# Splitting w_up in half rows behind eight tiles, and pacing GpSimd's weight loads by the tiles done

## The chip, the cores and the metric

One core of a Trainium2 chip. The time is device microseconds from the start to the end of the program on that core. TensorE (PE) does matmuls and loads their weights, VectorE (DVE) and ScalarE (ACT) do elementwise work, GpSimd (POOL) and SyncE (SP) here only issue DMAs; ACT issues some DMAs too.

## The reference, cut to what matters

`x` is 128 sequences of 32 rows of 512 values. Layer 0 sends each sequence through one of eight 512x512 matrices (chosen by a token), then through a base matrix with low-rank additions, and adds the result to `x`. Layer 1 is a gated feed-forward net of width 1376 with one of 16 low-rank adapters for each sequence, followed by a base matrix with four gated low-rank experts, and a residual.

```python
x = x + L0_ffn(L0_cond(x, weight, token_a))        # 512 -> 512 -> 512
gate = x @ W_gate.T + lora(x, A_gate[id], B_gate[id])
up   = x @ W_up.T   + lora(x, A_up[id],   B_up[id])
act  = silu(gate) * up                             # 1376 wide
down = act @ W_down.T + lora(act, A_down[id], B_down[id])
x = x + (down @ W.T + b + mixture_of_lora(down))
```

## The kernel before

Every float32 operand of a matmul is split into a high part (fp32r, written by ACT with a copy) and a low part (the operand less its high part, written by DVE), and a product is three matmuls: high by high, high by low, low by high. A helper `three` (L614 to L616) issues them.

The program has four stages. First, weights are combined: `w_down` with the last matrix of layer 1 (the "w2" table), and each of the eight adapters of layer 0 with its base matrix, into `c_hi` and `c_lo`. Second, the *apply* stage turns `x` into `x1`: the sequences are sorted by adapter into tiles of 128 rows, and each of the 34 tiles that these inputs give is 12 matmuls of 128x512 against its adapter's matrix (`apply`, L709). Third, there is a short passage in which the last `x1` tiles are stored and the first ones of the next stage are loaded and transposed. Fourth, 16 groups of 256 rows go through layer 1 (L767, L824 and others).

In the passage, SP's list waits for `xl` of the last tile before it loads the first adapters (L548), for the last tile's evacuation (L551) and for all stores of `x1` (L554); ACT and DVE split `w_gate` once they are through with the tiles (L1042, L1439).

The change is in the apply stage. Its loop is written out on each engine, and each engine does its own list in order:

- SP loads tile t of `x` into one of five buffers `xs` (four DMAs of 64 KB, L521).
- ACT copies it to `xh` (`split_x`, two buffers; it waits until PE is done with the tile before the last), then issues the store of a finished tile `x1o` to `x1_sorted` (`store_x1`, L998, 256 KB).
- DVE first moves the finished tile t from its PSUM bank to `x1o` and adds the bias (`evac_x1`, L1400). `x1o` has two buffers, so this waits for the landing of the store of tile t-2. Then it writes `xl` of tile t+2 (`split_x`, in helper `lo`, L1185).
- PE waits for `xl` of its tile, and for the evacuation of the tile two before it.

Beside this, the two large tables of layer 1 are fetched. `w_up` and `w_gate` have four rows each (a row is 128 x 1376 float32, 688 KB), which GpSimd loads into four buffers `stage` (L1625). The rows of `w_up` are split into `wu_hi` and `wu_lo` within the apply stage: the first ten tiles are written out ("peeled"), and behind tiles 2, 4, 6 and 8 ACT and DVE each split one whole row (`split_weights`, two instructions a row and engine, of 96 and 1280 columns: the row's first 96 columns lie apart from the rest). The rows of `w_gate` use the same four buffers, and are split after the last tile, as the tables of the first stage occupy their place until then.

GpSimd's queue before, in full:

```python
pool.wait_ge(tile_done, 1)
for n in range(KC):                     # KC = 4
    if n > 1:
        pool.wait_ge(stage_hi, n - 1)
    load(n, "w_up")
for n in range(KC):
    pool.wait_ge(stage_hi, n + 1)
    pool.wait_ge(stage_lo, n + 1)
    if n > 0:
        pool.wait_ge(stage_loaded[n - 1], 32)
    load(n, "w_gate")
```

`tile_done` counts the tiles that PE has finished, `stage_hi` and `stage_lo` the rows split by ACT and by DVE; `stage_loaded[n]` reaches 32 when row n of `w_gate` has landed.

Of the kernel before, what the change touches and what calls it, by code (L numbers as in the profile page):

```python
# [32 lines left out]
P = 128  # L33
NB, SEQ, D = 128, 32, 512
NA, NE, R40 = 8, 3, 40
F, NC2, R = 1376, 16, 16
# [3 lines left out]
KC = D // P  # L40
FB = (F + P - 1) // P
FW = [F - P * (FB - 1)] + [P] * (FB - 1)
FO = [sum(FW[:f]) for f in range(FB + 1)]
FX = FB * P
# [92 lines left out]
def adaln_ffn_program(nc, d, out):  # L137
    ctx = ExitStack()
    with ctx:
        def sem(name):  # L140
            return ctx.enter_context(nc.semaphore(name))
# [90 lines left out]
        wu_hi = Y.place("wu_hi", [P, KC, FX], F32R)  # L232
        wu_lo = Y.place("wu_lo", [P, KC, FX], F32R)
# [78 lines left out]
        xh_ready, xl_ready, tile_done, x1_ready = (sem(n) for n in ("xh_ready", "xl_ready", "tile_done", "x1_ready"))  # L312
        x1_stored = [sem(f"x1_stored{k}") for k in range(2)]
        stage_loaded = [sem(f"stage_loaded{k}") for k in range(4)]
        w2_loaded = [sem(f"w2_loaded{k}") for k in range(2)]
        stage_hi, stage_lo = sem("stage_hi"), sem("stage_lo")
        x1_loaded = [sem(f"x1_loaded{k}") for k in range(2)]
        agu_loaded, b2_loaded = sem("agu_loaded"), sem("b2_loaded")
        ad_loaded = [sem(f"ad_loaded{k}") for k in range(2)]
# [37 lines left out]
        def spans(table, c):  # L357

            return (table[:, c, 0:FW[0]], slice(0, FW[0])), (table[:, c, P:FX], slice(FW[0], F))

        def tails(tables, agu):

            rows = agu[:, :, :].rearrange("p b (c q r) -> p q c b r", c=KC, q=2)
            return [(t[:, :, FW[0]:P].rearrange("p c (s r) -> p c s r", s=2), rows[:, q, :, 4:6, :]) for q, t in enumerate(tables)]
# [15 lines left out]
        def slot(n):  # L380

            if n < ST_W:
                return stage[n % KC], stage_loaded[n % KC], n // KC + 1
            f = n - ST_W
            return w2_stage[f % 2], w2_loaded[f % 2], f // 2 + 1
# [525 lines left out]
        def _(act):  # L911
            def copy(dst, src):
                return act.activation(dst, src, ACT.Copy)  # L913
# [30 lines left out]
            for f in range(FB + 2):  # L944
# [8 lines left out]
                dst = w2_dram[f, 0:w, :] if f < FB else b2_dram[(f - FB) * P:(f - FB + 1) * P, :]  # L953
# [17 lines left out]
            def split_x(t, i, turns):  # L971

                act.wait_ge(xs_loaded[i % XS], 16 * SPT * (turns + i // XS + 1))
                wait(act, tile_done, t - 1)
                copy(xh[i % 2][:, :, :].rearrange("p c (j s) -> p c j s", j=SPT), xs[i % XS][:, :, :, :].rearrange("p j c s -> p c j s"))\
                    .then_inc(xh_ready, 1)
# [19 lines left out]
            def store_x1(t, k):  # L996
                act.wait_ge(x1_ready, t + 1)
                act.dma_start(x1_sorted[bass.ds(t * P, P), :] if not isinstance(t, int) else x1_sorted[t * P:(t + 1) * P, :],  # L998
                              x1o[k][:, :]).then_inc(x1_stored[k], 16)
# [11 lines left out]
            def split_weights(n, table):  # L1011
                src, loaded, turn = slot(n)
                act.wait_ge(loaded, 16 * turn)
                act.wait_ge(stage_hi, n)
                for dst, cols in spans(table, n % KC):
                    last = copy(dst, src[:, cols])
                last.then_inc(stage_hi, 1)

            def tiles_and_next(n, t, turns):
                for i in range(n):  # L1020
                    split_x(t + i + 2, i + 2, turns)
                    store_x1(t + i, i % 2)


            for t in range(ST_PEELED):
                split_x(t + 2, t + 2, 0)
                store_x1(t, t % 2)
                if t in (2, 4, 6, 8):
                    split_weights(t // 2 - 1, wu_hi)
            with act.Fori(ST_PEELED // LT, (2 * NPAIR - 2) // LT) as it:  # L1030
                tiles_and_next(LT, it * LT, it * (LT // XS))
            for p in range(NPAIR - 1, NT // 2 - 1):
                with act.If(pairs > p + 1):
                    for k in range(2):
                        t = 2 * p + k
# [139 lines left out]
        def _(dve):  # L1175
# [8 lines left out]
            def lo(dst, src, hi):  # L1184
                return dve.tensor_tensor(dst, src, hi.bitcast(F32), ALU.subtract)  # L1185
# [168 lines left out]
            def split_x(t, i):  # L1354

                dve.wait_ge(xh_ready, t + 1)
                lo(xl[i % 2][:, :, :].rearrange("p c (j s) -> p c j s", j=SPT), xs[i % XS][:, :, :, :].rearrange("p j c s -> p c j s"),
                   xh[i % 2][:, :, :].rearrange("p c (j s) -> p c j s", j=SPT)).then_inc(xl_ready, 1)
# [38 lines left out]
            def evac_x1(t, k, stored):  # L1397
                dve.wait_ge(tile_done, t + 1)
                wait(dve, x1_stored[k], stored)
                dve.tensor_tensor(x1o[k][:, :], bank[k][:, :], bias0[:, :], ALU.add).then_inc(x1_ready, 1)  # L1400
# [17 lines left out]
            def split_weights(n, table, his):  # L1418
                dve.wait_ge(stage_hi, n + 1)
                dve.wait_ge(stage_lo, n)  # L1420
                for (dst, cols), (hi, _) in zip(spans(table, n % KC), spans(his, n % KC)):
                    last = lo(dst, slot(n)[0][:, cols], hi)
                last.then_inc(stage_lo, 1)

            for t in range(ST_PEELED):
                evac_x1(t, t % 2, t // 2 * 16)
                split_x(t + 2, t + 2)
                if t in (2, 4, 6, 8):
                    split_weights(t // 2 - 1, wu_lo, wu_hi)
            with dve.Fori(ST_PEELED // LT, (2 * NPAIR - 2) // LT) as it:  # L1430
                tiles_and_next(it * LT, 0, LT)
            for p in range(NPAIR - 1, NT // 2 - 1):
# [17 lines left out]
            def split_agu(g):  # L1450
                dve.reg_load(dve_pair, is_pair[0:1, bass.ds(g, 1)])
                with dve.If_eq(dve_pair, 0):
                    dve.wait_ge(tail_hi_ready, g + 1)
                    if not isinstance(g, int) or g > 1:
                        dve.wait_ge(mix_done, 2 * g - 2)
                    lo(agu_lo[:, :, :, :], agu[:, :, :].rearrange("p b (q r) -> p q b r", r=R), agu_hi[:, :, :, :])
                dve.wait_ge(tail_hi_ready, g + 1)
                for (dst, rows), (hi, _) in zip(tails((wg_lo, wu_lo), agu), tails((wg_hi, wu_hi), agu)):
                    last = lo(dst, rows, hi)
                last.then_inc(tail_lo_ready, 1)  # L1460

                dve.tensor_tensor(mask[:, :].rearrange("p (j s) -> p j s", j=GB),
                                  key_at[:, bass.ds(g * GB, GB)].rearrange("p (j s) -> p j s", s=1).to_broadcast([P, GB, SEQ]),
                                  key_slot[:, bass.ds(g, 1)].rearrange("p (j s) -> p j s", s=1).to_broadcast([P, GB, SEQ]),
                                  ALU.is_equal).then_inc(mask_ready, 1)
# [154 lines left out]
        @block.gpsimd  # L1620
        def _(pool):
            pool.wait_ge(tile_done, 1)

            def load(n, src):
                pool.dma_start(stage[n][:, :], d[src][:, n, :]).then_inc(stage_loaded[n], 16)  # L1625

            for n in range(KC):
                if n > 1:
                    pool.wait_ge(stage_hi, n - 1)
                load(n, "w_up")  # L1630
            for n in range(KC):
                pool.wait_ge(stage_hi, n + 1)
                pool.wait_ge(stage_lo, n + 1)
                if n > 0:
                    pool.wait_ge(stage_loaded[n - 1], 32)
                load(n, "w_gate")
# [59 lines left out]
```

## Time and profile before

| | |
|---|---|
| time, median of 3 runs | 1135.76 us (1135.48 to 1136.03) |
| the profiled execution's own time | 1141.04 us, of which its span is 1139.1 us |
| mean granted TensorE clock | 0.982 |
| PE busy in the span | 1089.6 us (96%) |
| DVE, ACT busy | 552.1 us (48%), 454.0 us (40%) |
| apply stage, first matmul to last | 117.9 to 222.7 us |
| first matmul of layer 1 | 240.9 us |

The profile is one execution. Times within it are counted from the start of its span. The span is shorter than the execution's own time by what lies before its first and after its last instruction.

### The profile page before, as it was taken

Reading aid. Unit: us, or ns where it says so; the run is one execution under the profiler, and the core shown is the slowest. Engines: PE = TensorE matmul, PEld = TensorE weight load, DVE = VectorE, ACT = ScalarE, POOL = GpSimd, SP = SyncE. Lnnn points to the kernel's source line nnn. Section 1 sums busy time; section 2 is a strip of 40 time slices with the busy share of each in tenths; the row PEclk is TensorE's granted clock in tenths of the full one; section 3 lists DMA queues with packets and bytes.
Section 4 is the critical chain, followed back from the end, with each engine's and each line's share of the span. In section 5 each row is a group of like instructions: output and inputs, shape, how many; then the busy total and the mean of one; then the engine's idle time right before and its main releaser. Section 6 shows DMA issues by size and latency. Waiting matters only on the chain.

```text
span 1139.1 us, 26314 instructions
## 1 busy us (share of the span) xinstructions
PE 1089.6 (96%) x7996; PEld 1048.2 (92%) x7997; DVE 552.1 (48%) x1591; ACT 454.0 (40%) x1262; POOL 4.6 (0%) x12
## 2 busy tenths in 40 slices
PE   6999889867999999999999999999999999999996
PEld 6788668657999999999999999999999999999996
DVE  5465454453554544544454545454535453545453
ACT  3333222242443444444444444343525353434342
POOL 0000000000000000000000000000000000000000
PEclk9999899978999999999999999999999999999998
DMA  8432595443333232223222322232322232232311
GB/s 290 164 114 81 166 281 186 150 112 94 91 87 78 76 76 73 72 81 79 74 68 76 75 79 72 74 83 62 89 65 79 63 81 74 71 79 73 77 32 29
DMA packets 118610, 109.03 MB, mean 96 GB/s; under 512 B 53650, under 2 KB 89746, under 8 KB 117566
## 3 DMA queue, kind: packets, MB, share of 16 engines
q1 hardware_dynamic: 110382, 88.61, 28.4%
q10 hardware_dynamic: 6928, 12.76, 3.0%
q0 software_dynamic: 1152, 5.64, 1.8%
q8 instruction: 99, 1.62, 0.6%
q14 instruction: 49, 0.40, 0.1%
HBM read 86.05 MB, written 20.88 MB: 94 GB/s over the span
## 4 chain that ended last, share of the span: by engine, by line
PE 89%; SPq 4%; DMA 3%; issue 2%; DVE 1%; ACT 1%; DVEq 0%; ACTq 0%
PE bank L767 43%; PE bank L824 25%; PE bank L614 4%; PE bank L616 4%; PE bank L615 4%; PE bank L799 4%; DMA bdn<-in_b_down 1%; DMA x_sorted<-x1o 1%; PE bank L737 1%; SPq L413 1%; PE bank L858 1%; PE bank L859 1%; SPq L403 1%; SPq L421 1%; SPq L440 1%
## 5 line engine op out<-in xcount | busy, mean ns | idle before, releaser
L767 PE MATMUL bank<-xt_hi,wg_hi 128*128 128x256 f32 x704 | 200.0, 284 | 3.0 <-DVE wu_lo L1185 1.9
L1589 DVE TENSOR_TENSOR sg<-sg,bank 128x256 f32<-128x256 f32 (+1 forms) x176 | 73.7, 419 | 264.4 <-ACT sg L1141 264.4
L767 PE MATMUL bank<-xt_hi,wu_lo 128*128 128x256 f32 x704 | 199.8, 284 | 0.0
L767 PE MATMUL bank<-xt_hi,wu_hi 128*128 128x256 f32 x704 | 199.8, 284 | 0.0
L767 PE MATMUL bank<-xt_lo,wg_hi 128*128 128x256 f32 x704 | 199.8, 284 | 0.0
L767 PE MATMUL bank<-xt_lo,wu_hi 128*128 128x256 f32 x704 | 199.7, 284 | 0.0
L767 PE MATMUL bank<-xt_hi,wg_lo 128*128 128x256 f32 x704 | 199.7, 284 | 0.0
L1141 ACT ACTIVATE sg<-bank 128x256 f32<-128x256 f32 (+1 forms) x176 | 67.3, 382 | 309.7 <-PE bank L799 309.7
L824 PE MATMUL bank<-w_hi,act_hi 128*128 128x274 f32 (+1 forms) x704 | 158.1, 306 | 0.0
L824 PE MATMUL bank<-w_hi,act_lo 128*128 128x274 f32 (+1 forms) x704 | 152.3, 298 | 0.0
L824 PE MATMUL bank<-w_lo,act_hi 128*128 128x274 f32 (+1 forms) x704 | 151.8, 297 | 0.0
L767 PEld LDWEIGHTS bank<-xt_hi,wg_hi 128*128 128x128 f32 x704 | 135.2, 192 | 3.5 <-issue 2.3
L767 PEld LDWEIGHTS bank<-xt_hi,wu_lo 128*128 128x128 f32 x704 | 135.5, 192 | 0.0
L767 PEld LDWEIGHTS bank<-xt_hi,wu_hi 128*128 128x128 f32 x704 | 135.5, 192 | 0.0
L767 PEld LDWEIGHTS bank<-xt_lo,wu_hi 128*128 128x128 f32 x704 | 135.5, 192 | 0.0
L767 PEld LDWEIGHTS bank<-xt_hi,wg_lo 128*128 128x128 f32 x704 | 135.0, 192 | 0.0
L767 PEld LDWEIGHTS bank<-xt_lo,wg_hi 128*128 128x128 f32 x704 | 135.0, 192 | 0.0
L824 PEld LDWEIGHTS bank<-w_hi,act_hi 128*128 128x128 f32 (+1 forms) x704 | 113.8, 191 | 1.3
L824 PEld LDWEIGHTS bank<-w_lo,act_hi 128*128 128x128 f32 (+1 forms) x704 | 114.7, 190 | 0.0
L824 PEld LDWEIGHTS bank<-w_hi,act_lo 128*128 128x128 f32 (+1 forms) x704 | 114.4, 190 | 0.0
L913 ACT ACTIVATE act_hi<-sg 128x256 fp32r<-128x256 f32 (+1 forms) x176 | 73.6, 418 | 71.0 <-DVE sg L1589 71.0
L1489 DVE SCALAR_TENSOR_TENSOR b_x<-b_hi,b_sign,bst 128x256 fp32r<-128x256 f32 (+1 forms) x176 | 83.7, 475 | 21.3 <-ACT b_hi L913 19.5
(216 smaller groups left out, 1589.0 us busy)
## 6 DMA issues: line engine op xcount, KB each, us to landing
bst<-in_b_gu SPq DMA_DIRECT2D x128, 92.0 KB, 3.0
bst<-in_b_gu SPq DMA_DIRECT2D x128, 80.0 KB, 2.7
xs<-in_x SPq DMA_DIRECT2D x136, 64.0 KB, 2.1
x_sorted<-x1o ACTq DMA_DIRECT2D x34, 256.0 KB, 2.4
agu<-in_a_gu SPq DMA_DIRECT2D x128, 64.0 KB, 1.9
xo<-x_sorted SPq DMA_DIRECT2D x128, 64.0 KB, 1.8
out<-xo SPq DMA_DIRECT2D x124, 64.0 KB, 1.6
ad<-in_a_down SPq DMA_DIRECT2D x128, 48.0 KB, 1.8
```

The costliest lines, as they stand in the source:

```text
L403: sp.dma_start(agu[:, j, :], d["a_gu"][loras[j]]).then_inc(agu_loaded, 16)
L413: sp.dma_start(bst[h][j * R:(j + 1) * R, :, :], d["b_gu"][loras[j]][:, :, c0:c0 + FHC[h]])\
L614: pe.matmul(dst, lhs[0], rhs[0], start=start, stop=False)
L615: pe.matmul(dst, lhs[0], rhs[1], start=False, stop=False)
L616: return pe.matmul(dst, lhs[1], rhs[0], start=False, stop=stop)
L767: return pe.matmul(dst[:, q * GT:(q + 1) * GT], w[k][:, c, cols], (xt_hi, xt_lo)[m][:, c, :], start=(at == 0), stop=False, skip_group_chec ...
L799: last = pe.matmul(dst[0:FW[f], q * GT:(q + 1) * GT], b[0:rows, q, 0:FW[f]], t[0:rows, q, :], start=False, stop=(q == 1 and n == len(terms ...
L824: last = pe.matmul(bank[2 * u + h][:, a:b], lhs, table[0:w, f, c0 + a:c0 + b], start=(f == 0 and table is w2_hi and lhs is a_hi), stop=(f ...
L913: return act.activation(dst, src, ACT.Copy)
L1141: act.activation(sg[k][0:FW[f], :], gu_bank[k][0:FW[f], 0:GT], ACT.Silu).then_inc(silu_done, 1)
L1489: dve.scalar_tensor_tensor(b_x[k][:, :, 0:FW[f]], b_hi[k][:, :, 0:FW[f]].bitcast(F32), b_sign[:, bass.ds(g, 1)], bst[h][:, :, c0:c0 + FW[f ...
L1589: dve.tensor_tensor(s, s, gu_bank[k][0:FW[f], GT:2 * GT], ALU.mult).then_inc(mul_done, 1)
```

## The change

A row of `w_up` is no longer split whole behind every second tile. Each row is split in two halves, of 96 + 512 and of 768 columns, behind tiles 2 to 9: the first half of row 0 behind tile 2, its second half behind tile 3, and so on to row 3 behind tiles 8 and 9. A new semaphore `first_half_hi` tells DVE that ACT has written a first half; `stage_hi` and `stage_lo` still count whole rows. ACT and DVE have three instructions a row in place of two.

GpSimd's loads get waits on `tile_done`. Row n of `w_up` is loaded when 2n+1 tiles are done (1, 3, 5, 7); before, rows 0 and 1 were loaded together after one tile, and rows 2 and 3 when row 0 and row 1 were split by ACT. Row n of `w_gate` waits for 4n+10 tiles (10, 14, 18, 22) on top of what it waited for before.

```diff
+        def half_spans(table, c, h):
+            middle = 5
+            if h == 0:
+                return (table[:, c, 0:FW[0]], slice(0, FW[0])), (table[:, c, P:middle * P], slice(FW[0], FO[middle]))
+            return ((table[:, c, middle * P:FX], slice(FO[middle], F)),)
...
+            def split_half(n, h, table):                       # ACT
+                src, loaded, turn = slot(n)
+                if h == 0:
+                    act.wait_ge(loaded, 16 * turn)
+                    act.wait_ge(stage_hi, n)
+                for dst, cols in half_spans(table, n % KC, h):
+                    last = copy(dst, src[:, cols])
+                last.then_inc(first_half_hi if h == 0 else stage_hi, 1)
...
-                if t in (2, 4, 6, 8):
-                    split_weights(t // 2 - 1, wu_hi)
+                if 2 <= t < 2 + 2 * KC:
+                    split_half((t - 2) // 2, t % 2, wu_hi)
...
+            def split_half(n, h, table, his):                  # DVE
+                if h == 0:
+                    dve.wait_ge(first_half_hi, n + 1)
+                    dve.wait_ge(stage_lo, n)
+                else:
+                    dve.wait_ge(stage_hi, n + 1)
+                for (dst, cols), (hi, _) in zip(half_spans(table, n % KC, h), half_spans(his, n % KC, h)):
+                    last = lo(dst, slot(n)[0][:, cols], hi)
+                if h == 1:
+                    last.then_inc(stage_lo, 1)
...
-                if t in (2, 4, 6, 8):
-                    split_weights(t // 2 - 1, wu_lo, wu_hi)
+                if 2 <= t < 2 + 2 * KC:
+                    split_half((t - 2) // 2, t % 2, wu_lo, wu_hi)
...
             for n in range(KC):                                # GpSimd
-                if n > 1:
-                    pool.wait_ge(stage_hi, n - 1)
+                if n > 0:
+                    pool.wait_ge(tile_done, 2 * n + 1)
                 load(n, "w_up")
             for n in range(KC):
+                pool.wait_ge(tile_done, 2 * KC + 4 * n + 2)
                 pool.wait_ge(stage_hi, n + 1)
                 pool.wait_ge(stage_lo, n + 1)
```

## Rows read from the trace of the kernel before

**Rows 1.** Busy time by stretch (start:end in us, length, engines' busy us, granted clock, DMA share)

```profile
117.90:128.80 10.90, 10.90 (x49) 8.76 (x48) 4.25 (x7) 2.49 (x4) 1.19 (x2) 1.00 0.57 175
128.80:137.90 9.10, 5.67 (x15) 4.14 (x14) 4.15 (x6) 1.96 (x3) 0.53 (x1) 0.64 0.61 204
137.90:164.50 26.60, 23.25 (x98) 17.73 (x96) 15.69 (x23) 9.57 (x15) 2.64 (x5) 0.99 0.90 265
164.50:222.70 58.20, 56.81 (x249) 46.69 (x250) 27.02 (x41) 12.46 (x20) 0.00 (x0) 1.00 0.56 182
240.90:1135.00 894.10, 880.40 (x6989) 874.74 (x6988) 428.51 (x1355) 376.97 (x1142) 0.00 (x0) 0.99 0.28 74
```

**Rows 2.** ACT in order of time: start us, length us, instruction, idle before it

```profile
144.40 0.35 ACTq L998 DMA_DIRECT2D x_sorted<-x1o  x1
144.84 1.45 ACT L913 ACTIVATE wu_hi<-stage 128x96 fp32r<-128x96 f32 x2 [0.48 <-DVE x1o L1400]
...
150.17 0.34 ACTq L998 DMA_DIRECT2D x_sorted<-x1o  x1
...
174.63 0.63 ACT L913 ACTIVATE xh<-xs 128x512 fp32r<-128x512 f32 x1 [2.09 <-PE bank L616]
...
177.35 0.63 ACT L913 ACTIVATE xh<-xs 128x512 fp32r<-128x512 f32 x1 [2.09 <-PE bank L616]
```

**Rows 3.** PE in order of time: first matmuls of tiles, and one in between

```profile
132.61 0.79 PE L614 MATMUL bank<-c_hi,xh 128*128 x1 [3.43 <-DVE xl L1185]
...
133.62 0.63 PE L616 MATMUL bank<-c_hi,xl 128*128 x1
...
157.48 0.49 PE L614 MATMUL bank<-c_hi,xh 128*128 x1 [0.88 <-DVE xl L1185]
...
164.43 0.49 PE L614 MATMUL bank<-c_hi,xh 128*128 x1 [1.22 <-DVE xl L1185]
...
168.85 0.49 PE L614 MATMUL bank<-c_hi,xh 128*128 x1 [1.39 <-issue]
```

**Rows 4.** Chain that ended last, 112 to 160 us: start us, length us, what

```profile
122.65 8.06 DMA x_sorted<-x1o
```

**Rows 5.** GpSimd in order of time: issues of weight loads

```profile
121.16 1.19 POOL L1625 DMA_DIRECT2D stage<-in_w_up  x2 [120.72 <-PE bank L616]
134.08 0.53 POOL L1625 DMA_DIRECT2D stage<-in_w_up  x1 [11.74 <-ACT wu_hi L913]
...
149.17 0.53 POOL L1625 DMA_DIRECT2D stage<-in_w_gate  x1 [7.08 <-DMA stage<-in_w_gate]
```

**Rows 6.** DVE in order of time: evacuations, and one whole row's low part

```profile
143.67 0.69 DVE L1400 TENSOR_TENSOR x1o<-bank,bias 128x512 f32<-128x512 f32 x1
...
146.32 1.66 DVE L1185 TENSOR_TENSOR wu_lo<-stage,wu_hi 128x96 fp32r<-128x96 f32 x2 [1.24 <-ACT wu_hi L913]
...
156.05 0.69 DVE L1400 TENSOR_TENSOR x1o<-bank,bias 128x512 f32<-128x512 f32 x1 [1.01 <-DMA x_sorted<-x1o]
```

**Rows 7.** Instructions on tile stage: count, min/median/max ns, first and last start, shapes

```profile
L913 ACT ACTIVATE wu_hi<-stage x8: 283/770/1260, 132.3 to 152.1; 128x96 fp32r<-128x96 f32 x4, 128x1280 fp32r<-128x1280 f32 x4
L1185 DVE TENSOR_TENSOR wu_lo<-stage,wu_hi x8: 257/872/1485, 133.8 to 153.6; 128x96 fp32r<-128x96 f32 x4, 128x1280 fp32r<-128x1280 f32 x4
```

**Rows 8.** DMA queues, 169 to 209 us: packets, MB, share of 16 engines

```profile
q1 hardware_dynamic: 8641, 3.94, 35.8%
q10 hardware_dynamic: 2020, 3.68, 24.0%
```

**Rows 9.** DMA queues and issues, 115 to 225 us: as before; KB each, us to landing

```profile
q0 software_dynamic: 1152, 5.64, 18.2%
...
x_sorted<-x1o ACTq DMA_DIRECT2D x34, 256.0 KB, 2.4
```

**Rows 10.** DMA issues, 134 to 137 us: KB each, us to landing

```profile
stage<-in_w_up POOLq DMA_DIRECT2D x1, 688.0 KB, 4.2
x_sorted<-x1o ACTq DMA_DIRECT2D x1, 256.0 KB, 2.9
```

More of the change, by code:

```diff
@@ L316, in adaln_ffn_program @@
         stage_hi, stage_lo = sem("stage_hi"), sem("stage_lo")
+        first_half_hi = sem("first_half_hi")
         x1_loaded = [sem(f"x1_loaded{k}") for k in range(2)]
```

## Prediction

> **What bounds the kernel now.** I read the busy time by stretch first [rows 1]. Layer 1, from 240.9 us on, keeps PE busy 880.4 of 894.1 us; nothing of the change runs there. The change can only move the end of the apply stage, which runs from 117.9 to 222.7 us, 104.8 us. Its undisturbed pace is seen late in it, when ACT starts an `xh` at 174.63 and the next at 177.35 us, idle between them only for PE [rows 2]: 2.72 us a tile, and PE is the bound. 34 tiles at that pace are 92.5 us, so the stage loses 104.8 - 92.5 = 12.3 us. That is the most that the change can give back here.
>
> Where the 12.3 us lie: the stretch from 128.8 to 137.9 us has PE idle for 3.43 us [rows 3], and in it the granted clock is 0.64 on average [rows 1], as the tile after the gap runs at the lower level of 1.2 GHz: a matmul takes 0.63 us there [rows 3]. In the order of time, matmuls of this tile start 0.43 us apart (132.61 to 133.62 holds a slower first one) in place of 2.72/12 = 0.227, so the tile costs about 12 x 0.2 + 0.1 = 2.5 us more. Gap and clock are some 6.0 us together. The stretch from 137.9 to 164.5 us has a DMA share of 0.90, against 0.56 afterwards [rows 1], and PE idle 26.60 - 23.25 = 3.35 us; the first matmul of a tile after a gap is also 0.1 us longer (0.49 for 0.39). A last gap of 1.39 us follows at 168.85 [rows 3].
>
> What the gaps wait for: the chain of waits shows a store of `x1o` that takes 8.06 us to land [rows 4], against a median of 2.4 [rows 9]. It was issued 1.5 us after GpSimd had issued two weight loads together [rows 5], 1.4 MB at once. DVE cannot evacuate tile 2 until that store frees its buffer; `xl` of tile 4 stands behind the evacuation in DVE's list, and PE behind `xl`. Later gaps are the same with one load: GpSimd issues a load at 149.17 [rows 5], ACT a store at 150.17 [rows 2], and DVE waits for that store until 156.05 [rows 6], 5.9 us; PE is then idle 0.88 us, and 1.22 and 1.39 us after the next two loads [rows 3]. So the loss is weight loads crowding out the stores.
>
> **How late a store may be.** DVE's evacuation at 143.67 is followed by ACT's store issue at 144.40 [rows 2, 6], 0.73 us later. A buffer is needed again two tiles later, 5.44 us, so a store that lands within 5.44 - 0.73 = 4.7 us delays nothing. From an evacuation's start PE's next input takes about 0.6 (the evacuation, 0.69, overlapped) + 0.68 (`xl`, of the same shape as the evacuation) + 0.13 = 1.4 us, and a tile lasts 2.72, so DVE may lag by 1.3 us before PE waits. A store of up to 6.0 us costs PE nothing if DVE had no lag before it.
>
> **Part 1: the loads of w_up, paced.** Rows 0 and 1 are no longer issued together; there is one load for two tiles, over tiles 0 to 9. What the DMA engines must do in two tiles: in 40 undisturbed us (14.7 tiles) loads of `x` and stores took 35.8% + 24.0% [rows 8], 1.63 us a tile. The eight weight loads took 18.2% of 110 us [rows 9], 20.0 us, so 2.50 us each. Two tiles and a load are 2 x 1.63 + 2.50 = 5.76 us against PE's 5.44: 0.32 us too much for each of four loads, partly absorbed by the five `x` buffers. Store and load begin nearly together (the load when tile 2n is done, the store 0.73 us later), so the first store of each pair meets the whole load. The nearest rows for its landing are 2.9 us beside one load in thin traffic [rows 10] and 5.9 us with loads back to back [rows 2, 6]. At 2.9 no tile waits; at 5.9, once DVE's lag is used up, each pair costs 0.88 to 1.39 us. The traffic here lies between, nearer to full, since the load comes in each pair but not back to back. I take 0.5 us a pair, 2.0 us in all, bounds 0.3 and 1.3 a pair (1.2 to 5.2).
>
> The Trainium skill, "DMA: Bandwidth & Descriptors", section "Anatomy of one DMA", prices a GpSimd load at about 2 us plus its bytes at 436 GB/s, an estimated 3.6 us for 704,512 bytes, of which 1.6 us moves data; the lightest landing in this trace is 4.2 us [rows 10]. With 1.6 for 2.50 the two tiles need 4.9 us of the DMA engines, which fits under 5.44, and this term would be nothing.
>
> **Part 2: the loads of w_gate, paced.** One load for four tiles, where they now follow each other at 6 to 7 us: 4 x 1.63 + 2.50 = 9.0 us of DMA work in 10.9. DVE has no splits then, and its lag is gone after two tiles. Bounds: 0, if the store lands within 6.0 us, and 1.3 each, as now. I take the nearer low end, 0.2 each, 0.8 us. The last load is issued at tile 22, about 33 us before `w_gate` is split, against a landing of 4 to 8 us; hidden by the twelve tiles left.
>
> **Part 3: half rows.** ACT's row took 1.45 us [rows 2] and DVE's 1.66 [rows 6]. From the ends in [rows 7], ACT takes 283 + 0.825 ns a column above 96, DVE 257 + 1.037. First half: ACT 0.28 + 0.63 (512 columns, [rows 2]) - 0.09 overlap = 0.82; DVE 0.26 + 0.69 - 0.08 = 0.87. Second: ACT 0.84, DVE 0.95. The four added instructions on each engine cost ACT 4 x 0.2 and DVE 4 x 0.16 us, hidden under PE (ACT and DVE are busy under half of the time). But both halves stand in one loop: evacuation, 1.17 us until ACT may begin (143.67 to 144.84, [rows 2, 6]), high half, low half, next evacuation: 1.17 + 0.82 + 0.03 + 0.87 = 2.89 and 1.17 + 0.84 + 0.03 + 0.95 = 2.99 us, against 2.72. DVE falls behind by 0.22 us a tile, 1.5 to 1.8 us over eight tiles, of which 1.3 are covered: 0.2 to 0.5 us. Whole rows ran 4.31 us in the same way (143.67 to 146.32 + 1.66) and then one plain tile, 5.6 for two, so this is hardly new. The lag and Part 1's store waits are the same wait of DVE, so I leave it inside the 2.0.
>
> **Part 4: the first jam.** With one load before tile 2's evacuation, store 0 should land in about 4 us. The gap of 3.43 goes, and with it the clock drop: the later gaps, up to 1.39 us, stand in stretches granted 0.99 and 1.00 [rows 1, 3]. Left: 0.
>
> **Sum.** Left of 12.3 us: 2.0 + 0.8 = 2.8. Gain 9.5 us. All that follows hangs on the tiles (SP at L548, L551, L554; the `w_gate` splits come after the last evacuation), so layer 1 starts as much earlier. The profiled execution's 1141.04 becomes 1131.5 (span 1139.1 to 1129.6); the median of the runs, 5.3 us below it, 1135.76 becomes 1126.3.
>
> **Rivals.**
> A. *Spreading doesn't help the stores:* every load still costs its gap. For it: single loads do so now [rows 3]. Mean gap (0.88 + 1.22 + 1.39)/3 = 1.16, plus 0.1 for the first matmul: 1.26 x 8 = 10.1 us left, gain 2.2, 1133.6. Against: those came back to back at a DMA share of 0.90. The skill's same page, section "Issuing engines are not separate DMA queues", says that all issuers share the same 16 DMA engines and interleave; the bytes are indeed unchanged, and by that rule alone the time would be A's.
> B. *No wait is left:* stores land as in [rows 10], in 2.9 us. Left is DVE's lag of 0.5, gain 11.8, 1124.0. It is what the page's price in Part 1 would give.
> C. *The new wait is the load itself, slower than before:* a load comes only two tiles before ACT needs it, 5.44 + 1.17 = 6.6 us after tile 2n is done. Behind ACT's wait in its list stand the next `xh` and store, for which DVE and PE wait. Nothing happens until a landing exceeds 6.6 + 1.3 = 7.9 us; it turns the sign where four gaps exceed 12.3 us, 3.1 us each, a landing of 11. Four gaps as at 132.61, each with its slow tile, 6.0 us: 24 us, less 12.3: 1147.5. Against: a load lands in 4.2 us alone, and even the store behind two loads took 8.06.
> D. *The end doesn't follow:* the passage before layer 1 is set by something that the tiles don't move, about 1135.8. Little speaks for it, as the three waits named in the sum all count tiles.
>
> **How the numbers follow.** Chances: forecast 0.58, B 0.17, A 0.14, C 0.06, D 0.05. A measurement of this kernel tells 0.2%, 2.3 us, from no change. Faster: 0.58 + 0.17 + 0.09 of A, whose 2.2 lies on the edge, = 0.84; same: 0.05 of D + 0.04 of A = 0.09; slower: C and a remainder, 0.07. The forecast's own range goes by its bounds: left 1.2 to 5.2 + up to 1.5 for the second part, 1124.7 to 1130.2. The range that leaves out 2 in 10 takes in B and reaches towards A: 1123.2 to 1132.5.
>
> **What the profile will show.** Right, if the stage's stretch shrinks to about 95 us at a granted clock of 1.00, if GpSimd's issues lie near 121, 126, 132, 137, 145, 156, 167 and 178 us, if no store takes over 6 us, and if PE's first layer 1 matmul is near 231 us. Part 1 fails if PE gaps of a microsecond stand at every pair from tile 4 to 10, Part 2 if they stand at 147 to 180 us, Part 3 if DVE's evacuations wait for neither PE nor a store there, and C holds if ACT waits for `stage`.

## The result

The changed kernel takes 1132.55 us (median of 6, 1128.77 to 1132.97) against 1135.89 us of before (median of 6, 1134.93 to 1139.64): ratio 0.9958, 95% interval 0.9939 to 0.9977, some 4.8 us faster and between 2.6 and 6.9. (The medians lie 3.3 us apart, the means, 1136.57 and 1131.82, 4.8.) Forecast were 1126.3 us, by its own bounds 1124.7 to 1130.2, and a gain of 9.5 us. A second measurement, `after_2` below, gave 0.9970 (0.9956 to 0.9984).

The profiled executions differ by more than the medians: 1141.04 us before, 1132.48 us after, 8.6 us. So the first thing to ask is which of the two differences is the change's.

**The profile after.** Busy time by stretch of the changed kernel (start:end in us, length, PE, PEld, DVE, ACT, POOL busy us, granted clock, DMA share, GB/s):

```profile
118.57:128.40 9.83, 9.83 (x44) 7.94 (x44) 4.99 (x9) 2.50 (x4) 1.19 (x2) 1.00 0.50 159
128.40:137.90 9.50, 8.89 (x40) 7.04 (x39) 6.30 (x12) 4.25 (x8) 0.53 (x1) 1.00 0.98 304
137.90:152.80 14.90, 14.90 (x66) 11.50 (x64) 11.23 (x19) 6.80 (x12) 1.06 (x2) 1.00 0.87 271
152.80:192.00 39.20, 38.48 (x169) 31.36 (x168) 18.95 (x30) 9.48 (x15) 1.60 (x3) 1.00 0.82 256
```

The clock is at its upper level throughout, where [rows 1] had 0.64 from 128.8 to 137.9 us. The DMA engines' work is now spread further over the stage: a share of 0.82 from 152.8 to 192 us, where [rows 1] had 0.90 and then 0.56. All gaps of PE from tile 0 to the first matmul of layer 1, which answer to [rows 3]:

```profile
135.90 0.49 PE L622 MATMUL bank<-c_hi,xh 128*128 x1 [0.61 <-DVE xl L1202]
...
192.01 0.49 PE L622 MATMUL bank<-c_hi,xh 128*128 x1 [0.73 <-DVE x1o L1417]
...
224.59 1.97 PE L745 MATMUL bank<-ident,xo 128*128 128x128 f32 x8 [10.54 <-DMA xo<-x_sorted]
228.79 0.55 PE L775 MATMUL bank<-xt_hi,wg_hi 128*128 128x256 f32 x1 [2.23 <-DVE wu_lo L1202]
```

Two gaps in the stage, 1.34 us, in place of seven with 8.2. From the start of its first matmul (118.57) to that of its last (213.67) the stage takes 95.1 us; before it took 105.3 in the same measure (117.89 to 223.17). Layer 1 starts at 228.79 in place of 238.16 us; both ends of before's measure, from its first profile:

```profile
223.17 0.39 PE L616 MATMUL bank<-c_hi,xl 128*128 x1
...
238.16 0.55 PE L767 MATMUL bank<-xt_hi,wg_hi 128*128 128x256 f32 x1 [1.91 <-DVE wu_lo L1185]
```

The table ahead of the prediction has 222.7 and 240.9 us for these two, which is not the last and not the first matmul. So the prediction's 12.3 us lost are 12.8 by the measure used from here on, and its "near 231 us" is 228.7.

In place of the long store of [rows 4], the chain of waits has two stores (start, length), neither over 6 us:

```profile
123.33 3.87 DMA x_sorted<-x1o
...
128.39 5.98 DMA x_sorted<-x1o
```

GpSimd's issues, which answer to [rows 5], come one by one with the tiles:

```profile
121.85 0.66 POOL L1653 DMA_DIRECT2D stage<-in_w_up  x1 [121.42 <-PE bank L624]
127.44 0.53 POOL L1653 DMA_DIRECT2D stage<-in_w_up  x1 [4.93 <-PE bank L624]
...
147.67 0.53 POOL L1653 DMA_DIRECT2D stage<-in_w_gate  x1 [7.93 <-PE bank L624]
```

In this execution the stage loses about what was forecast: 2.6 us over the 92.5 of a stage without gaps, where 2.8 were expected.

### The profile page after: what moved, and what is told of

Its sections match the earlier page's. It is cut to its first block, busy times and chain, and to the rows that moved or that the text cites. A ratio compares the mean times of both kernels' runs of the same rounds, so it can differ in the third digit from the quotient of the medians.

```text
span 1130.6 us, 26325 instructions
## 1 busy us (share of the span) xinstructions
PE 1089.1 (96%) x7996; PEld 1048.4 (93%) x7997; DVE 552.0 (49%) x1595; ACT 454.6 (40%) x1266; POOL 4.6 (0%) x12
## 4 chain that ended last, share of the span: by engine, by line
PE 91%; SPq 4%; DMA 2%; issue 2%; DVE 1%; ACT 1%; DVEq 0%; ACTq 0%
PE bank L775 43%; PE bank L832 25%; PE bank L622 5%; PE bank L624 5%; PE bank L623 5%; PE bank L807 4%; PE bank L745 1%; SPq L421 1%; DMA wd<-in_w_down 1%; DMA x_sorted<-x1o 1%; PE bank L866 1%; PE bank L867 1%; SPq L411 1%; SPq L429 1%; SPq L448 1%
```

## The experiments

Stage below means from the start of the first matmul of the apply stage to that of its last, in the run's profile. "Later" is from the first matmul of layer 1 to the end of the span.

| run | time, us (runs) | ratio to before (95%) | span | stage starts | stage | later |
|---|---|---|---|---|---|---|
| before, first profile | | | 1139.1 | 117.89 | 105.3 | 900.9 |
| before_1 | 1136.28 (1) | | 1134.4 | 117.09 | 101.4 | 900.9 |
| before_2 | 1138.43 (1) | | 1136.5 | 118.07 | 102.1 | 900.7 |
| before_3 | 1134.72 (1) | | 1132.8 | 116.65 | 100.1 | 901.3 |
| changed, first profile | 1132.55 (6) | 0.9958 (0.9939 to 0.9977) | 1130.6 | 118.57 | 95.1 | 901.8 |
| after_1 | 1138.16 (1) | | 1136.2 | 120.67 | 99.1 | 901.5 |
| after_2 | 1133.82 (12) | 0.9970 (0.9956 to 0.9984) | 1133.9 | 120.58 | 96.1 | 902.1 |
| after_3 | 1133.62 (1) | | 1131.7 | 117.33 | 96.8 | 902.3 |
| after_pad | 1133.59 (12) | 0.9973 (0.9960 to 0.9987) | 1130.7 | 117.33 | 97.0 | 901.3 |
| loads_only | 1135.51 (12) | 0.9979 (0.9964 to 0.9994) | 1133.1 | 116.83 | 100.9 | 900.6 |
| halves_only | 1137.66 (12) | 1.0012 (0.9997 to 1.0027) | 1134.7 | 117.54 | 101.1 | 900.9 |
| half_loads | 1131.53 (8) | 0.9959 (0.9945 to 0.9973) | 1130.0 | 117.86 | 94.6 | 902.5 |
| spread | 1129.00 (6) | 0.9935 (0.9920 to 0.9951) | 1125.6 | 117.07 | 92.5 | 900.7 |
| thin_after | 1128.50 (1) | | 1126.6 | 117.56 | 92.5 | 901.3 |

Runs of before beside these went from 1134.2 to 1141.0 us; the first profile's 1141.04 lies above all of them.

**The kernel before, profiled again** (no edit; before_1 and before_2).

> The kernel before, unchanged, profiled again. Theory 1 (the apply stage of before differs from execution to execution, and the first profile caught a bad one): first matmul of layer 1 earlier than 236 us, against 238.2 in the first profile, and the own time nearer to 1136 than to 1141. Theory 2 (the stage is always as long, and the change loses 5 us elsewhere): first matmul of layer 1 at 238 us within 0.5, whatever the own time.

> As before_1, a second copy. Theory 1: its gap ahead of tile 4 and the number of matmuls at the lower clock level differ from those of the first profile, the sum of the losses being 5 to 12 us. Theory 2: the same gap of 3.4 us and the same one tile at the lower level, 12.3 us lost.

Theory 1 holds. Gaps of PE at the first jam of before_1:

```profile
130.17 0.49 PE L614 MATMUL bank<-c_hi,xh 128*128 x1 [1.79 <-DVE xl L1185]
...
134.39 0.49 PE L614 MATMUL bank<-c_hi,xh 128*128 x1 [1.21 <-DVE xl L1185]
```

The gap ahead of tile 4, 3.43 us in [rows 3], is 1.79 here and 1.91 in before_2, and the tile behind it runs at the upper clock: 0.49 us for its first matmul where [rows 3] had 0.79, and a granted clock of 1.00 in the stage. Layer 1 starts at 233.5 and 235.8 us in place of 238.2. The stage loses 8.9 and 9.6 us over 92.5, not 12.8. From the first matmul of tile 3 to that of tile 6, the first profile took 14.5 us and these two 11.8, where three tiles at PE's pace take 8.2. What follows layer 1's first matmul is the same within 0.2 us, so the 4.7 and 2.6 us by which these spans are shorter arose before it.

**A fourth profile of it** (before_3).

> The kernel before, a fourth profile. If a jam with a tile at the lower clock is rare: gap ahead of tile 4 of 1.8 to 2 us, apply stage 101 to 102.5 us, no lower clock between 45 and 55 us. If it is common: 104 to 105.5 us as in the first.

Gap 1.77 us, stage 100.1 us: still less lost, 7.6 us, and less than the 101 to 102.5 us expected of the stage. A jam with a tile at the lower clock was seen in one of before's four profiles. How often it comes is open: of the 59 further executions of before that were timed beside the experiments, 29 had a mean granted clock of 0.982 or less (0.982 is the first profile's), and on each of the three chips their median time is 2.1 to 2.6 us above that of the others. Where in the program they lost the clock isn't on record.

**The changed kernel, profiled again** (no edit; after_1, after_2, after_3).

> The changed kernel, unchanged, profiled again. Both theories: apply stage 94 to 96 us long, first matmul of layer 1 at 228 to 230 us. What differs from its first profile (own time 1132.5) shows which part of the program varies without the change.

> The changed kernel once more, beside the others on one chip. Theory 1 (the prediction took too bad an execution of before, and the changed stage too varies by a few us): ratio to before 0.994 to 0.998, apply stage 95 to 100 us. Theory 2 (a fixed loss elsewhere): apply stage 95 us in every execution and the rest of the span longer than before by 4 us or more.

> The changed kernel, a fourth profile. If the lower clock between 45 and 55 us, seen in all three profiles of it and in none of the seven others, belongs to the kernel: there again, apply stage starts at 118.5 us or later. If it was chance: absent, start at 117 to 118 us. Apply stage 95 to 99 us either way.

The changed stage varies too: 95.1, 99.1, 96.1 and 96.8 us, 4.3 us lost on average, in place of 2.8; the fourth time its start also lay early, at 117.33. The stage of after_1 and its start of layer 1, 234.7 us, lie outside the 94 to 96 and 228 to 230 us expected. Gaps of PE in after_1, the longest stage:

```profile
137.89 0.49 PE L622 MATMUL bank<-c_hi,xh 128*128 x1 [0.50 <-DVE xl L1202]
...
144.61 0.49 PE L622 MATMUL bank<-c_hi,xh 128*128 x1 [0.88 <-DVE xl L1202]
...
151.21 0.49 PE L622 MATMUL bank<-c_hi,xh 128*128 x1 [0.79 <-DVE xl L1202]
...
183.26 0.49 PE L622 MATMUL bank<-c_hi,xh 128*128 x1 [1.66 <-DVE xl L1202]
...
198.05 0.49 PE L622 MATMUL bank<-c_hi,xh 128*128 x1 [0.70 <-issue]
```

The largest is behind a paced load of `w_gate`. In the order of time on GpSimd, ACT and DVE of after_1:

```profile
173.75 0.53 POOL L1653 DMA_DIRECT2D stage<-in_w_gate  x1 [10.35 <-PE bank L624]
```

```profile
174.34 0.34 ACTq L1006 DMA_DIRECT2D x_sorted<-x1o  x1
```

```profile
181.83 0.69 DVE L1417 TENSOR_TENSOR x1o<-bank,bias 128x512 f32<-128x512 f32 x1 [4.24 <-DMA x_sorted<-x1o]
```

Load and store are released by the same tile, so the store is issued 0.6 us after the load: it lands 7.4 us later, though no other weight load is under way. That is longer than the longest store of before_1 (7.0 us), but it is the exception: the other eleven stores that were issued 0.4 to 0.6 us behind the loads of tiles 14, 18 and 22, in these four profiles, took 5.0 to 5.8 us. Behind the loads of `w_up` the worst was 6.0 us in the first profile, and 6.9 in after_3, with a gap of PE ahead of tile 6:

```profile
127.18 6.92 DMA x_sorted<-x1o
```

```profile
135.62 0.49 PE L622 MATMUL bank<-c_hi,xh 128*128 x1 [1.57 <-DVE xl L1202]
```

The four starts are 118.57, 120.67, 120.58 and 117.33 us. The three late ones show, in the first stage, a lower granted clock from 44 to 56 us; the stretch in after_2 and in before_1:

```profile
44.00:56.00 12.00, 12.00 (x51) 9.16 (x49) 5.16 (x8) 3.90 (x8) 0.00 (x0) 0.72 0.26 70
```

```profile
44.00:56.00 12.00, 12.00 (x76) 9.81 (x75) 5.16 (x8) 5.58 (x11) 0.00 (x0) 1.00 0.36 108
```

PE is counted as busy through both, but gets through 51 matmuls in after_2 in place of 76. In all three the clock falls at the end of eight matmuls that start 0.43 us apart, which the profile draws together in one line; here in after_2 and in spread, which has no fall:

```profile
44.12 4.20 PE L684 MATMUL bank<-g,enc 40*128 40x512 f32 x8
```

```profile
43.67 3.70 PE L685 MATMUL bank<-g,enc 40*128 40x512 f32 x8
```

All 14 profiles have these eight, and the first profile of the changed kernel has them at the same time as spread, at 43.66 us, with a fall. after_1 lost clock earlier too: 0.89 from 10 to 40 us, where the others have 0.94 or 1.00. Of 14 profiles only three of the four of the changed kernel have the fall, and none of the ten others, though all run the same instructions up to there; after_3 is the same program without it. Whether the changed program invites it, four profiles don't tell.

**The two halves of the change apart.** loads_only has GpSimd's new queue and whole rows:

```diff
-                if n > 1:
-                    pool.wait_ge(stage_hi, n - 1)
+                if n > 0:
+                    pool.wait_ge(tile_done, 2 * n + 1)
                 load(n, "w_up")
             for n in range(KC):
+                pool.wait_ge(tile_done, 2 * KC + 4 * n + 2)
```

> GpSimd's new pacing with whole rows split behind tiles 2, 4, 6 and 8, as before. If the gain is all in the loads (the prediction's Parts 1, 2 and 4): apply stage 95 to 97 us, time within 1.5 us of the changed kernel. If halves carry a part: 2 us or more slower than the changed kernel, with gaps of PE behind the whole rows at tiles 4 to 10.

halves_only has `half_spans`, both `split_half` and their calls, and the queue of before.

> GpSimd's queue as before the change, rows split in halves behind tiles 2 to 9. If the loads carry the gain: first jam as in the kernel before (a gap of 1.8 to 3.4 us ahead of tile 4), time within 1.5 us of before. If the halves carry it: 2 us or more faster than before.

Pacing alone gives 0.9979. Half rows alone give nothing that can be told (1.0012, the interval holds 1): the first jam is there, and a second one, the two only marked gaps of PE in that profile:

```profile
130.64 0.49 PE L622 MATMUL bank<-c_hi,xh 128*128 x1 [1.80 <-DVE xl L1202]
...
151.60 0.49 PE L622 MATMUL bank<-c_hi,xh 128*128 x1 [3.81 <-DVE xl L1202]
```

Its chain of waits shows the store of 8.88 us that the second stands behind, and PE falls to the lower clock after it, as in [rows 3]:

```profile
141.19 8.88 DMA x_sorted<-x1o
```

```profile
153.33 0.63 PE L622 MATMUL bank<-c_hi,xh 128*128 x1
```

loads_only lost the first jam (a gap of 0.76 us ahead of tile 5), but kept eight gaps of 0.25 to 1.41 us, 6.0 us in all; 95 to 97 us were expected of its stage if the loads carried the whole gain. Its interval and that of the changed kernel overlap, so the times don't settle what half rows add once the loads are paced; the one profile, 100.9 us against 95.1 to 99.1, points to something.

**The weight bytes taken away** (thin_after: the changed kernel, each load cut to a tenth; layer 1 gets other weights, so only the time up to it is read; THIN is 128).

```diff
+                if src == "w_up":
+                    pool.memset(stage[n][:, THIN:F], 0.0).then_inc(stage_set, 1)
+                    pool.wait_ge(stage_set, n + 1)
-                pool.dma_start(stage[n][:, :], d[src][:, n, :])
+                pool.dma_start(stage[n][:, 0:THIN], d[src][:, n, 0:THIN])
```

> The changed kernel with its eight weight loads cut to 128 of 1376 columns (GpSimd sets the rest of w_up's rows to zero first, so layer 1 is computed with wrong weights): same instructions on ACT, DVE and PE, a tenth of the weight bytes. If the stage's remaining loss is stores held up by weight bytes: stores within 3 us, no gap of PE, apply stage 92.5 to 93.2 us. If the splits' own chain on ACT and DVE costs: gaps remain at tiles 4 to 11, 0.5 us or more in all.

No gap of PE is left, and the stage takes 92.5 us (first and last matmul):

```profile
117.56 0.42 PE L623 MATMUL bank<-c_hi,xh 128*128 x1
...
210.06 0.39 PE L625 MATMUL bank<-c_hi,xl 128*128 x1
```

DMA issues from 115 to 225 us (KB each, median us to landing):

```profile
x_sorted<-x1o ACTq DMA_DIRECT2D x34, 256.0 KB, 2.5
...
stage<-in_w_up POOLq DMA_DIRECT2D x4, 64.0 KB, 2.9
```

All splits and tiles are those of the changed kernel, so the 2.6 to 6.6 us that it loses come with the bytes of the weight loads. One thing more differs: the loads of `w_up` are issued 1.5 us later, behind the zeroing of their buffers; those of `w_gate` are not, and their gaps are gone as well. The chain of half rows by itself costs nothing that shows.

**The loads cut in two** (half_loads), with a semaphore for each half; the loads' waits are (cut, with comments added)

```diff
-                    pool.wait_ge(tile_done, 2 * n + 1)           # a row of w_up
+                pool.wait_ge(tile_done, m + 1)                   # half m of 8
...
-                pool.wait_ge(tile_done, 2 * KC + 4 * n + 2)      # a row of w_gate
+                pool.wait_ge(tile_done, 10 + 2 * m)              # half m of 8
```

> As changed, but each load is cut in two of 304 and 384 KB, one for each tile (w_up) or for two tiles (w_gate). If the remaining gaps come from a store that meets a whole load: stores land within 5 us, gaps gone but for 0.5 us, apply stage 93 to 94.5 us, 2 to 3 us faster than the changed kernel. If they come from the sum of bytes: as the changed kernel within 1 us.

Nearly what was expected if the gaps come from a store that meets a whole load: 94.6 us (93 to 94.5 expected), one marked gap, and a longest store of 6.2 us (5 expected). Its 1131.53 us stand beside 1133.82 of after_2 on the same chip, but the two intervals overlap. The gap:

```profile
190.75 0.49 PE L623 MATMUL bank<-c_hi,xh 128*128 x1 [0.58 <-issue]
```

**The loads and splits over the whole stage** (spread; half loads as above, DVE's list edited as ACT's; cut, with comments added):

```diff
-        ST_PEELED = LT
+        ST_PEELED = 2 * LT
...
+                pool.wait_ge(tile_done, 2 * m + 1)               # halves of w_up
+                pool.wait_ge(tile_done, 17 + 2 * m)              # halves of w_gate
...
-                if 2 <= t < 2 + 2 * KC:
-                    split_half((t - 2) // 2, t % 2, wu_hi)
+                if t % 2 == 0 and 2 <= t < 2 + 4 * KC:
+                    split_half((t - 2) // 4, (t - 2) // 2 % 2, wu_hi)
```

> Half loads as in half_loads, but one for two tiles over the whole stage (w_up from tile 1 to 15, its halves split behind tiles 2 to 16; w_gate from 17 to 31), with 20 tiles written out in place of 10. If only the crowding of loads and stores costs: apply stage 92.5 to 93.5 us, the fastest of all, about 1130 us. If something else in the stage (the chain of splits, the loads of x) costs: no faster than half_loads.

The fastest of all, 1129.00 us, 0.9935 of before (0.9920 to 0.9951), 7.7 us less than before's 1136.71 on this chip. PE has no gap from the first to the last matmul of the stage:

```profile
117.07 0.42 PE L623 MATMUL bank<-c_hi,xh 128*128 x1
...
209.57 0.39 PE L625 MATMUL bank<-c_hi,xl 128*128 x1
```

A store still takes longer than in [rows 9] (median 2.4 there), but never over 5.4 us, under the 6.0 that DVE's lag covers:

```profile
x_sorted<-x1o ACTq DMA_DIRECT2D x34, 256.0 KB, 3.7
...
stage<-in_w_up POOLq DMA_DIRECT2D x4, 384.0 KB, 4.5
```

Loads and splits were spaced out together, so the run doesn't tell what each of the two gives.

**Other places in memory** (after_pad: seven register loads more on ACT and on DVE ahead of the splits of `w_gate`).

```diff
+            for _ in range(7):
+                act.reg_load(act_pad, counts[0:1, 0:1])
             for n in range(KC, ST_W):
                 split_weights(n, wg_hi)
```

> The changed kernel with seven register loads added on ACT and on DVE between the apply stage and the splits of w_gate (0.3 us or so, in the passage), which move all later instructions of these engines in memory. If the 0.1 us that each second group of layer 1 takes more with half rows comes from where the loop's instructions lie: groups back at 54.7 us, 0.8 us less. If it comes from the change itself: 54.8 us. The lower clock between 45 and 55 us, if it hangs on where the program lies: absent.

The groups stay at 54.8 us, and the time at that of the changed kernel. This shift of the loop doesn't take the 0.1 us away; other shifts weren't tried. The lower clock is absent, as in after_3 without the shift, so it tells nothing here.

## Why the prediction was wrong

**The step that failed** is the baseline of the sum: that the stage loses 12.3 us, read from one execution and taken off the median of the runs. That execution's 5.3 us above the median stood in the text as an offset that both kernels share; most of it was the stage itself, 105.3 us long there and 100.1 to 102.1 in the other three profiles. By one measure over 92.5 us, the four profiles of before lose 12.8, 8.9, 9.6 and 7.6 us, mean 9.7.

**Part 4** held the larger part of the excess. The jam ahead of tile 4 was priced at 6.0 us with its tile at the lower clock; the other three profiles have gaps of 1.8 to 1.9 us there, 1.2 ahead of tile 5, and no such tile, 3.6 us in all from tile 3 to tile 6 (6.3 in the first profile by the same count). It does go away as forecast: no profile of the changed kernel has a gap ahead of tile 4, and the stage's granted clock is 1.00. Three of the four have one ahead of tile 6, of 0.5 to 1.6 us.

**Part 1**, 2.0 us for the paced loads of `w_up`, and **Part 2**, 0.8 us for those of `w_gate`: together 2.8, measured 2.6, 6.6, 3.6 and 4.3 us, mean 4.3. The mechanism is right (thin_after, half_loads). The starts of the tiles, counted against those of spread, show where the loss lies (us; the first load of `w_gate`, at tile 10, falls into the first column):

| changed kernel | up to tile 14 | tile 14 to 25 | behind tile 25 |
|---|---|---|---|
| first profile | 1.5 | 0.0 | 1.1 |
| after_1 | 3.4 | 2.0 | 1.2 |
| after_2 | 1.8 | 0.5 | 1.3 |
| after_3 | 2.9 | 0.3 | 1.1 |
| mean | 2.4 | 0.7 | 1.2 |

Part 1 was 0.4 us short. Part 2's store waits came out at 0.7 for 0.8, most of it the one store of 7.4 us in after_1; the others landed within the 6.0 us at which its low bound has 0. What the sum lacks is the last column: the gap ahead of tile 26, which no store sets (last section). A gap of this kind in before, 1.39 us at 168.85 [rows 3], was read as a store's.

**Part 3** is right about the loop and off in its figure, and the sign set for its failure did appear. In the first profile of the changed kernel DVE's evacuations from 137.25 to 151.36 us wait for neither PE nor a store; they come 2.82 us apart (14.11 us for five tiles), where 2.94 were forecast and PE's pace is 2.72. So the loop of half rows sets the pace there, 0.5 us in five tiles, once a late store has used up the cover. With the weight bytes gone, thin_after has the same loop and no loss.

Not foreseen was that "later" grows: 901.5 to 902.3 us in the changed kernel, mean 901.9, against a mean of 900.95 before. Of that, some 0.1 us in every second group of layer 1 (54.81 to 54.84 for 54.71 to 54.75) stand in every profile with half rows but spread's, in halves_only and thin_after too, whose "later" is nevertheless 900.9 and 901.3 by a shorter first group; why is open.

**What adds up:** the stage is 102.2 us before and 96.8 after, means over four profiles each: 5.5 us. "Later" costs 0.9 us more. 4.6 us are left, against 4.8 (2.6 to 6.9) and 3.4 (1.8 to 5.0) measured. Beside the forecast of 9.5 us, the baseline was 2.6 us too large, what is left 1.5 too small, and "later" was missing with 0.9. This sum leaves out that the changed kernel's stage starts 1.9 us later in these profiles (119.3 for 117.4 us, means), by the lower clock in the first stage. With it 2.7 us are left, and the mean spans of the four and four profiles do differ by 2.6. Which of the two is the change's gain hangs on whether the late start belongs to it, which is open.

**The rivals.** B, no wait left, is what thin_after and spread show at 92.5 us, so it was a question of how the loads are cut and spaced. A is nearest in time (1133.6), but not by its mechanism: of eight loads, one to four cost a gap, and its time starts from the same 12.3 us, so that it comes near is luck. The Trainium skill, "DMA: Bandwidth & Descriptors", section "Issuing engines are not separate DMA queues", has the DMAs of all issuers interleave on the same 16 engines; the traces agree, as the stores' median rises from 2.5 to 3.7 us between thin_after and spread. That A's time follows from it they don't bear out, since spread moves the same bytes and loses nothing. C didn't occur: no profile of the changed kernel has ACT waiting for `stage`. D is wrong: the passage takes 14.8 to 15.6 us in all profiles, whenever the stage ends.

By the Trainium skill, "DMA: Bandwidth & Descriptors", section "Anatomy of one DMA", a load of 64 KB would take an estimated 2.0 + 65,536/436,000 = 2.15 us; thin_after's take 2.4 to 2.9. For the whole rows, 3.6 by that estimate, the medians here are 5.0 to 6.4 us beside stores and loads of `x`; the measured times decide.

## What to carry to other kernels

If the profiled execution stands clearly above the median of the runs, look for the part of the profile that can vary (a gap followed by a lower clock, say), take the gain that hangs on it off the sum, or profile again before sizing anything. Then ask what a load that is released by the same event as a store does to it: here the stores issued some 0.6 us behind a load of `w_gate` took 5.0 to 7.4 us, against a median of 2.5 with the weight bytes gone. Pacing helped by taking two loads apart (loads_only), but with all bytes moved PE was without a gap only when smaller pieces, and their splits, were spaced over more of the stage (spread). Cutting the bytes away is the test for whether anything else stands in the way. And a gap that the profile marks `issue`, as at 168.85 in [rows 3], isn't to be counted with the waits beside it.

## What the runs showed of the hardware

The granted clock in the first stage fell for some microseconds in three of 14 executions (0.72 from 44 to 56 us in after_2, 51 matmuls in place of 76). Before it fell, PE had eight matmuls 0.43 us apart; all profiles have them, and eleven show no fall, so what decides isn't shown. By the clock, an estimated 12 x 0.28 = 3.4 us are lost there, and 1.7 us in the two others at 0.86.

A gap of 0.58 to 1.4 us, at the end of the weight loads or some microseconds behind it, isn't a store's. In the first profile it is at 192.01 us, in after_1 at 198.05; counted back from the stage's end both are tile 26, the first of a turn of PE's loop (tiles 2, 8, 14, 20, 26), and 168.85 in [rows 3] is tile 14. The evacuation that the profile names at 192.01 is of the tile that has just ended, for which PE doesn't wait yet; PE's weight load was idle 1.15 us for nothing that the profile shows. Eleven profiles have such a gap, at tile 14 in those of before and at tile 26 in the others; thin_after, spread and halves_only don't. It was counted as a third store gap in rival A; what delays PE there wasn't tested.
